# Graph block on one core: masked scores kept in PSUM until the exponential, four score banks and three for turned tiles

## The edit

Four banks instead of three hold scores, three instead of four hold turned tiles. The reduction writes the masked scores back into the score bank. The exponential reads that bank and writes the ring. The wait for the ring slot moves from the reduction to the exponential, and the score matmul waits for the exponential four tiles back instead of the reduction. The copies of turned tiles stand earlier in their engines' orders.

```diff
--- before.py
+++ after.py
@@ -1436,12 +1436,12 @@
     TILES = T * HEADS
     RING = 8
     LAG = 5
-    T_BANKS = 4
+    T_BANKS = 3
     COPIER = "DDAAADAADDDADADA"
     ACT_TILES = [n for n in range(TILES) if COPIER[n] == "A"]
     DVE_TILES = [n for n in range(TILES) if COPIER[n] == "D"]
 
-    COPY_AFTER = [3, 3, 0, 0, 0, 2, 0, 3, 1, 1, 1, 0, 2, 0, 2, 0]
+    COPY_AFTER = [1, 1, 0, 0, 0, 1, 0, 1, 1, 1, 1, 0, 1, 0, 1, 0]
     COPY_AT = [n + LAG + after for n, after in enumerate(COPY_AFTER)]
     for mine in (ACT_TILES, DVE_TILES):
         order = [COPY_AT[n] for n in mine]
@@ -1455,10 +1455,10 @@
     assert sum(PV_AT.values()) == HEADS * T and all(n % HEADS == 0 for n in PV_AT.values())
     PV_RANGE = [(sum(PV_AT.get(i, 0) for i in range(n)), sum(PV_AT.get(i, 0) for i in range(n + 1))) for n in range(TILES)]
 
-    S_BANKS = 3
-    S_BANK = [n % S_BANKS for n in range(TILES - 1)] + [1]
-
-    S_BACK = [next(k for k in range(1, TILES) if S_BANK[n - k] == S_BANK[n]) for n in range(TILES)]
+    S_BANKS = 4
+    T_BANK = [n % T_BANKS for n in range(TILES - 1)] + [1]
+
+    T_BACK = [next(k for k in range(1, TILES) if T_BANK[n - k] == T_BANK[n]) for n in range(TILES)]
 
     mask, q_st, k_st = keep["pL"][1][:, :, :].bitcast(F32), keep["q_st"], keep["k_st"]
 
@@ -1528,7 +1528,7 @@
             wait(eng, pv_mm, CREDIT + b - 1)
         it, h = divmod(m, HEADS)
         dst = p_t[par][:, h, :, it * 128:(it + 1) * 128]
-        src = ps_t[m % T_BANKS][:, :].rearrange("p (j i) -> p j i", j=T)
+        src = ps_t[T_BANK[m]][:, :].rearrange("p (j i) -> p j i", j=T)
         return dst, src
 
     def sync(sp):
@@ -1615,7 +1615,8 @@
                 wait(act, s_max, TILES * b + n + 1)
                 if n == 0:
                     wait(act, rl_done, b - 1)
-                act.activation(s_ring[:, n % RING, :], s_ring[:, n % RING, :], ACT.Exp,
+                wait(act, t_mm, TILES * b + n - RING + 1)
+                act.activation(s_ring[:, n % RING, :], ps_s[n % S_BANKS][:, :], ACT.Exp,
                                bias=low[:, n:n + 1], scale=-1.0, accum_out=lsum[par][:, n:n + 1]).then_inc(p_done, 1)
 
         def tail():
@@ -1659,10 +1660,9 @@
                 if n == RECIP_AT and started(b, 1):
                     recip(b - 1, 1 - par)
                 wait(dve, s_mm, CREDIT + TILES * b + n + 1)
-                wait(dve, t_mm, TILES * b + n - RING + 1)
                 settle(dve, waits_met)
 
-                dve.tensor_tensor_reduce(s_ring[:, n % RING, :], ps_s[S_BANK[n]][:, :], mask[:, n // HEADS, :],
+                dve.tensor_tensor_reduce(ps_s[n % S_BANKS][:, :], ps_s[n % S_BANKS][:, :], mask[:, n // HEADS, :],
                                          -SCALE, 3.0e38, ALU.add, ALU.min, low[:, n:n + 1]).then_inc(s_max, 1)
                 if n == FIN_AT and started(b, 2):
                     finish(b - 2, par)
@@ -1698,10 +1698,11 @@
             if isinstance(b, int) and b == 0 and n < T_BANKS:
                 s, value = keep["bank_free"][S_BANKS + n]
             else:
-                s, value = copied(n - T_BANKS, b) if n >= T_BANKS else copied(n - T_BANKS + TILES, b - 1)
+                m = n - T_BACK[n]
+                s, value = copied(m, b) if m >= 0 else copied(m + TILES, b - 1)
             wait(pe, s, value)
             for j in range(T):
-                mm = turned(pe, ps_t[n % T_BANKS][:, j * 128:(j + 1) * 128],
+                mm = turned(pe, ps_t[T_BANK[n]][:, j * 128:(j + 1) * 128],
                             s_raw[:, n % RING, j * 128:(j + 1) * 128], ident_r)
             mm.then_inc(t_mm, 1)
 
@@ -1719,8 +1720,8 @@
                     wait(pe, qk_in[par], parity_count(b, par, 128))
                 if not started(b, 1) and n < S_BANKS:
                     wait(pe, *keep["bank_free"][n])
-                wait(pe, s_max, TILES * b + n - S_BACK[n] + 1)
-                pe.matmul(ps_s[S_BANK[n]][:, :], q_st[par][:, h, it * 128:(it + 1) * 128],
+                wait(pe, p_done, TILES * b + n - S_BANKS + 1)
+                pe.matmul(ps_s[n % S_BANKS][:, :], q_st[par][:, h, it * 128:(it + 1) * 128],
                           k_st[par][:, h, :], start=True, stop=True).then_inc(s_mm, 1)
                 if n >= LAG:
                     transposes(n - LAG, b)
@@ -1762,14 +1763,14 @@
             for mine in (ACT_TILES, DVE_TILES):
                 wait(pe, *copied(max(m for m in mine if m <= early), LAST_B))
             wait(pe, v_in[LAST_PAR], 16 * (LAST_B // 2 + 1))
-            wait(pe, s_max, TILES * LAST_B + 13)
+            wait(pe, p_done, TILES * LAST_B + 13)
             last_values(0, 0, T // 2)
             for n in range(TILES - LAG + 2, TILES):
                 transposes(n, LAST_B)
             last_values(0, T // 2, T)
             for m in (ACT_TILES[-1], DVE_TILES[-1]):
                 wait(pe, *copied(m, LAST_B))
-            wait(pe, s_max, TILES * B)
+            wait(pe, p_done, TILES * B)
             last_values(1, 0, T)
             for half in range(2):
                 wait(pe, last_copy, half + 1)
```

## What the kernel has to compute

```python
def L1(h, W, adj):                      # h: 16 x 512 x 128
    q, k, v = split_heads(h @ W)        # 4 heads of 32
    mask = where(adj == 0, -inf, 0.0)
    scores = einsum('bhid,bhjd->bhij', q, k) / sqrt(32) + mask
    attn = softmax(scores, axis=-1)
    return einsum('bhij,bhjd->bhid', attn, v)

h = relu(layernorm(x)); x = x + L0(h, adj)      # ODE, 8 steps
h = relu(layernorm(x)); x = x + L1(h, W, adj)   # attention
```

## Where the time went without the edit

| | before |
|---|---|
| time, median of 3 runs | 641.24 us (640.82 to 641.51) |
| profiled execution, its own time | 640.3 us |
| its span | 638.5 us |
| PE busy | 613.2 us (96%) |
| VectorE (DVE) busy | 456.2 us (71%) |
| ScalarE (ACT) busy | 411.2 us (64%) |
| mean granted TensorE clock | 0.991 |

### Its profile

One profiled execution on the slowest core, in us unless ns is written; L12 is line 12 of the kernel. 1 busy time (PEld: TensorE's weight loads), 2 busy tenths in 40 slices (PEclk: granted clock), 3 DMA queues, 4 the chain that ended last, 5 costly groups with the idle time before them and its releaser, 6 DMA issues.

```text
span 638.5 us, 12984 instructions
## 1 busy us (share of the span) xinstructions
PE 613.2 (96%) x3743; PEld 476.1 (75%) x3743; DVE 456.2 (71%) x1303; ACT 411.2 (64%) x987; POOL 127.6 (20%) x122
## 2 busy tenths in 40 slices
PE   8999999999999999999999888999999999999997
PEld 6688987899878998788997667666666666666664
DVE  6766453555545456363343779999999999999995
ACT  6354322523446225461132779999999999999995
POOL 5332253022520134301134400000111000000000
PEclk9999999999999999999999997999999999999999
DMA  3010200301444103340027899788888887887831
GB/s 119 18 51 16 67 17 1 116 33 34 166 148 149 33 33 133 141 152 3 32 83 231 171 371 330 156 190 189 184 186 186 185 186 183 186 188 183 187 92 42
DMA packets 48805, 82.58 MB, mean 129 GB/s; under 512 B 5121, under 2 KB 13953, under 8 KB 48641
## 3 DMA queue, kind: packets, MB, share of 16 engines
q1 hardware_dynamic: 48336, 82.07, 47.7%
q10 hardware_dynamic: 432, 0.07, 0.1%
HBM read 52.76 MB, written 29.36 MB: 129 GB/s over the span
## 4 chain that ended last, share of the span: by engine, by line
PE 58%; ACT 31%; issue 8%; DVE 2%; DMA 1%; ACTq 0%; DVEq 0%
ACT v L1618 20%; ACT p_t L1604 9%; PE ps_v L108 6%; PE ps_v L110 6%; PE ps_v L109 6%; PE ps_u L108 5%; PE ps_u L110 5%; PE ps_u L109 5%; PE ps_z L1297 5%; PE ps_z L1302 5%; PE ps_z L1298 5%; PE ps_p L567 3%; PE ps_k L89 1%; PE ps_u L89 1%; PE ps_t L89 1%
## 5 line engine op out<-in xcount | busy, mean ns | idle before, releaser
L1618 ACT ACTIVATE v<-v,low 128x512 f32<-128x512 f32 x256 | 183.9, 731 | 2.5 <-DVE low L1665 2.3
L1665 DVE CUSTOM_DVE_ANT_0 v<-ps_s,pL 128x512 f32<-128x512 f32 x256 | 167.5, 683 | 3.8 <-PE ps_s L1723 1.4
L89 PEld LDWEIGHTS ps_t<-ident,v_raw 128*128 128x128 f32 x1024 | 113.3, 142 | 42.9 <-ACT p_t L1604 10.4
L89 PE MATMUL ps_t<-ident,v_raw 128*128 128x128 f32 x1024 | 122.7, 244 | 12.2 <-ACT p_t L1604 10.5
L1723 PE MATMUL ps_s<-pL,pH 128*128 128x512 f32 x256 | 123.6, 485 | 2.3 <-DVE low L1665 1.1
L1638 DVE COPY p_t<-ps_t 128x512 f32<-128x512 f32 x128 | 88.0, 688 | 1.5 <-PE ps_t L89 1.5
L1604 ACT ACTIVATE p_t<-ps_t 128x512 f32<-128x512 f32 x128 | 76.2, 595 | 1.4 <-PE ps_t L89 1.2
L1723 PEld LDWEIGHTS ps_s<-pL,pH 128*128 128x128 f32 x256 | 48.7, 190 | 30.8 <-DVE low L1665 17.7
L1589 POOL TENSOR_TENSOR o_n<-o_n,x 128x512 f32<-128x512 f32 x15 | 19.3, 1290 | 253.7 <-DVE o_n L1649 253.7
L1132 DVE TENSOR_TENSOR ut<-ps_u,ut 128x512 fp32r<-128x512 f32 x44 | 30.4, 690 | 51.3 <-ACT ut L981 51.3
L108 PE MATMUL ps_v<-rH,ut 128*128 128x384 f32 x192 | 64.9, 338 | 0.0
(11 more groups left out here) (258 smaller groups left out, 1070.5 us busy)
## 6 DMA issues: line engine op xcount, KB each, us to landing
pH<-qk_dram SPq DMA_DIRECT2D x64, 256.0 KB, 6.7
pL<-qk_dram SPq DMA_DIRECT2D x64, 256.0 KB, 7.6
qk_dram<-qk SPq DMA_DIRECT2D x12, 512.0 KB, 3.3
x_ln<-in_x SPq DMA_DIRECT2D x16, 256.0 KB, 2.9
x_res<-in_x SPq DMA_DIRECT2D x16, 256.0 KB, 2.6
x_dram<-v SPq DMA_DIRECT2D x16, 256.0 KB, 3.1
v_sb<-v_dram SPq DMA_DIRECT2D x16, 256.0 KB, 9.3
x<-x_dram SPq DMA_DIRECT2D x16, 256.0 KB, 5.3
```

The costliest lines, as they stand in the source:

```text
L89: return pe.transpose(out.bitcast(F32R), raw, ident[:, :])
L1618: act.activation(s_ring[:, n % RING, :], s_ring[:, n % RING, :], ACT.Exp, bias=low[:, n:n + 1], scale=-1.0, accum_out=lsum[par][:, n:n + 1 ...
L1665: dve.tensor_tensor_reduce(s_ring[:, n % RING, :], ps_s[S_BANK[n]][:, :], mask[:, n // HEADS, :], -SCALE, 3.0e38, ALU.add, ALU.min, low[:, ...
```

## On the chip

The edit cost 2.3% of the run time.

The changed kernel takes 655.50 us (655.30 to 657.02, four runs), the kernel before, beside it on the same chip, 641.05 us. The medians are 14.4 us apart. The ratio estimated from all runs, with its interval, is 1.0234 (95% interval 1.0221 to 1.0246); the medians alone give 1.0225. The profiled execution has a span of 655.1 us at a granted clock of 0.992 and is the slowest of the four (657.02 us); the others have spans of 653.5 to 653.9 us.

A forecast was written before the change was run, and what follows sets the result against it. The prediction took VectorE to become the bound in place of ScalarE, capping the gain at 2 to 3 us. With 5 us lost against 2.5 gained it forecast 643.7 us, range 637.0 to 656.0.

The forecast's parts named there:

- ScalarE sets the end, VectorE follows by a hair: Attention stage before the change: ScalarE busy without a break, VectorE for 39.66 of 40.00 us, TensorE only feeding them.
- 41 ns less on each exponential, 10.5 us of relief for ScalarE, capped at 2 to 3 us by VectorE: 256 attention exponentials read PSUM, 591 instead of 632 ns each; VectorE's small idle share limits the gain.
- the cap: Attention stage: VectorE becomes the bound, its idle share about 2 us over roughly 250 us, limiting the gain to 2-3 us.
- the hold: Score bank kept through reduction and exponential, so TensorE is at most four tiles ahead of ScalarE; 5 us lost.
- VectorE's output to PSUM, taken as free: The reduction's output goes to PSUM in the attention stage; no row priced it, so it was counted at no cost.
- The score bank held through the exponential, 5 us lost: At value-product bursts VectorE starves, 0.3 us each, two per batch, 16 batches: 9.6 us at most, about half hidden.
- Three banks for turned tiles also make TensorE wait for copies that stand later in ScalarE's order: Turned tiles in the attention stage: TensorE waits for ScalarE's copies; no separate size given.
- the sum: Attention stage total: 5 us lost to starved bursts against 2.5 us gained, giving 643.7 us.
- The strongest way to the other side: Quicker ScalarE lets four tiles gather before VectorE, no burst starves it: 638.5 us; faster by over 0.2% had chance 0.38.

## Afterwards

### Why the prediction had the direction right and the size wrong

The main cause is the split of the PSUM banks: by the traces, the step from four to three banks for turned tiles, paid for the fourth score bank. With only the bank split and the copy places changed, and the scores going through SBUF as before, the kernel took 655.8 us against 640.4, as long as the full change (655.5 us). With the same copy places and four turned banks it took 640.8 us, no change. A turned tile now waits, as a rule, for a copy three tiles back instead of four, and at two places of each batch two tiles back. TensorE runs its program in order, so the next scores are late as well: in 160 us its weight loads waited 29 times for ScalarE's copies instead of 10, it entered its two bursts of value products per batch with less lead, and VectorE, nearly full before, came to idle behind them, 0.55 and 0.36 us in one batch.

Step by step:

- "ScalarE sets the end, VectorE follows by a hair." Right. VectorE worked 197.80 of 200 us from 420 to 620 us before; of a period of 15.61 us that leaves 15.44 us of work.
- "41 ns less on each exponential, 10.5 us of relief for ScalarE, capped at 2 to 3 us by VectorE." The 41 ns were right for ScalarE's pace: from one start to the next an exponential takes 0.70 to 0.73 us from SBUF and 0.66 to 0.68 us from PSUM, about 0.04 us less, though its mean duration fell by only 22 ns (731 to 709). With neither engine full the cap no longer describes the kernel. Some of the gain may have reached the end all the same: with three turned banks and the reduction writing SBUF, the version with both the exponential from PSUM and the hold took 653.1 us, the one with neither 655.8 us. The Trainium skill, "Perfetto Trace Analysis", section "Optimizing Scalar/DVE Operations", puts ScalarE's access overhead, as engine-busy time, at about 93 ns on SBUF and 51 ns on PSUM. The trace agrees: that is a difference of 42 ns, and the starts of the exponentials moved closer by about 0.04 us.
- "VectorE's output to PSUM, taken as free." Missed, a small term. In the kernel before, with only the reduction's output sent to PSUM (the exponential then works on old contents of the ring), it cost 2.3 us (642.7 against 640.4), and sending it back to SBUF in the changed kernel (the exponential then works on unmasked scores) gave 2.4 us. That by itself eats the capped gain.
- "The score bank held through the exponential, 5 us lost." As the one wait added to the kernel before, the hold cost 5.0 us. That the size fits is partly luck: the estimate was two starved bursts per batch of 0.3 us each, half hidden. Measured were 0.43 us of idle VectorE behind one of the two bursts and none behind the other. The parts that the prediction names for the gap between scores (1.86, 0.3 and 0.5 us) add up to 2.66 us and not 2.9. And the ring of eight wasn't what bounded TensorE before: its transposes wait for the exponential five tiles back, which lets it be six tiles ahead, so the hold took away two tiles and not four. What the hold costs in the changed kernel, on top of three turned banks, no run shows; together with the exponential from PSUM it gained 2.7 us there.
- "Three banks for turned tiles also make TensorE wait for copies that stand later in ScalarE's order." This sentence is the failed step. It named the main cause, gave it no term of its own in the sum, and the sum (5 lost, 2.5 gained) left it out. Bank split and copy places alone measured 15.4 us. The diff alone gave what was needed to see it: the list of banks has a last entry that makes tile 15 follow tile 13 and tile 1 follow tile 15, two tiles apart instead of four; tiles 0 and 2 stay four apart, and every other tile is three.
- The strongest way to the other side, no starving and 638.5 us, didn't happen: VectorE was busy 37.5 to 38.2 of every 40 us, where it had been about 39.5.

Three steps lead from the kernel before to the changed one: the bank split with the copy places, 640.4 to 655.8 us (15.4 more); the exponential from PSUM with the hold, to 653.1 us (2.7 less); the reduction's output in PSUM, to 655.5 us (2.4 more). Together 15.1 us; in its own comparison, beside the kernel before at 641.05 us, the change measured 14.4 us. The single costs on the kernel before (15.4, 5.0 and 2.3 us) add up to 22.7. The hold and the three banks both shorten TensorE's lead over ScalarE, so it is likely that they overlap, but the exponential's gain is in the difference too, and no run parts them.

On VectorE the loss looks like this. In the changed kernel a batch at the full granted clock takes 16.72 us, of which VectorE idles 0.91 us and works 15.81 us, against 0.17 and 15.44 us before: 0.74 us more idle and 0.37 us more work. Times 13 periods this is 9.6 us of waits and 4.8 us of work, together the measured 14.4 us. Sending the reduction's output back to SBUF gave only 2.4 us, so the added work isn't all a price of the write that the end would feel.

The Trainium skill, "Perfetto Trace Analysis", section "Optimization Strategy", says that the same gap repeating on the engine that should be saturated can mean too few buffers for the next tile. The trace agrees: VectorE's wait of about 0.55 us and TensorE's of 0.66 and 0.42 us come back in every batch.

What stays open: how much of the 15.4 us comes from the two places with a bank reused after two tiles, and how much from three instead of four elsewhere. No run separated them. Nor was the added score bank tried apart from the lost bank for turned tiles, or three turned banks with the late copies of before.

### What to carry to other kernels

When a change moves a buffer from one pool to another, price the pool that shrinks as carefully as the one that grows: write for each tile which release it waits for, and where that release stands in the other engine's order. A tile count that doesn't divide by the number of banks can make one or two reuse distances shorter than the rest; look at those first, above all on an in-order engine that feeds all others. A cost measured alone need not come in full beside another one: here three single costs of 22.7 us stood against a measured 14.4. And read what an instruction is worth to a full engine from start to start, not from its duration.

### What the runs showed of the hardware

VectorE's reduction with its output in PSUM instead of SBUF kept its start-to-start time of 0.60 to 0.62 us behind a copy, but took 0.65 us behind another such reduction (0.61 us with the output in SBUF), and the read of its accumulator became 143 ns instead of 84 ns in the median. ScalarE's exponential with a row sum takes about 0.04 us less from start to start when it reads PSUM, though its mean duration fell by only 22 ns. Its duration isn't a fixed price: in one batch of the changed kernel, while ScalarE worked on without a gap, exponentials went from 0.69 to 0.78 us and the reads of the accumulator from 0.19 to 0.30 us, with the starts still 0.66 us apart.
